# Context projections that stream as many columns as they load, and a first batch of loads held back

## The chip, the cores and the metric

The program runs on all 8 cores of one Trainium2 chip, each with its own quarter of the frames' work; there is no traffic between cores. The metric is the device time in microseconds of the slowest core. Engines: PE (TensorE, matmuls; PEld is its weight load), DVE (VectorE), ACT (ScalarE), POOL (GpSimd), SP (SyncE, which only issues DMAs here). PE's clock is granted by the chip at one of two levels, shown as 0.50 (1.2 GHz) and 1.00 (2.4 GHz).

## What is computed

Two metaformer layers on 32 frames of 56x56 positions and 96 channels. The change touches only the beginning of layer 0:

```python
x = x + _L0_conv_ref(_ln_c(x), ...)       # layer 0, first half
    # in it, per position:
    xt = xt @ w_ft + b_ft                 # temporal context (96 columns) and 3 gates
    ctx_t, gates_t = (xt[..., :C], xt[..., C:])
    xs = x @ w_f + b_f                    # q (96), spatial context (96) and 3 gates
    q, ctx, gates = (xs[..., :C], xs[..., C:2 * C], xs[..., 2 * C:])
    # then depthwise convolutions over 3x3 and 5x5 and over time, gates, w_h, w_ht, w_proj
x = x + _L0_ffn_ref(_ln_t(x), ...)        # fp8-rounded MLP; then layer 1 likewise
```

## The kernel before

Each core works through the stages in order: A (the projections above), B (layer 0's convolutions), C and F (products, projection and layer 0's MLP), G (layer 1's convolution) and the last MLP. Every engine has its own instruction list, written out by hand, and semaphores order them; the helper `turns` writes the loop of each stage.

Stage A runs 28 turns, one per chunk of 112 positions (two image rows) with all 8 frames. A chunk is loaded twice by SP: `load_x(n)` in rows by position (`a_x`, for the deviations) and `load_xc(n)` in rows by channel (`a_xc`, for PE), 336 KB each. DVE takes the moments of `a_x` (`bn_a`, L300), ACT the square root (`sd_a`, L309), and ACT sends the 896 deviations as one more row of `a_xc` by a DMA of its own (`sd_row`, L773), so that the bias is scaled along. One semaphore, `a_xc_in`, counts both `load_xc` and `sd_row` of a buffer (16 each). PE's turn for chunk n is then

- `q(n)` (L533): stationary the weights, 448 columns of the chunk stream;
- `s_ctx(n)` (L539), four products: stationary 112 columns of the chunk (taken with a stride of 8), the 99 columns of `wf[:, C:]` stream;
- `t_ctx(n, h)` (L547), seven products: stationary 128 contiguous columns of the chunk, the 100 columns of `wft` stream.

All of it is float32, and each product shows as two instruction pairs (weight load and matmul) in the trace: 2 + 8 + 14 matmuls in a turn. ACT copies q out (`q_out`, L779) and the spatial context (`s_out`, L785), SP stores q (`store_q`), DVE scales the temporal context out (`rstd_t` L975, `t_out` L980). In turn k DVE does `bn_a(k + 4)` before `t_out(k - 1, 0)`, and `t_ctx(n, 0)` waits for `t_out(n - 1, 0)`: so `t_ctx(1)` needs x of chunk 5. Turns 3 and 6 also hold 12 transposes of the MLP weights.

XBUF, CBUF and QBUF are the numbers of buffers of `a_x`, `a_xc` and `a_q`. `keep_warm` (L513) issues products of the identity with itself, 128 columns stationary and 128 streamed, that nobody reads: `WARM_A` (8) of them ahead of stage A, `WARM_B` (16) behind it.

Of the kernel before, what the change touches and what calls it, by code (L numbers as in the profile page):

```python
# [19 lines left out]
ACT = mybir.ActivationFunctionType  # L20
# [6 lines left out]
C = 96  # L27
T = 8
OWN = 4
W = 56  # L30
R = W // 2
POS = 2 * W
SLABS = R * OWN
HALF = OWN * POS
TP = 128
TPOS = TP // T
# [3 lines left out]
CG = C + 3  # L40
WIDTHS = (0, C + CG, C + 2 * CG + 1, 2 * C + 2 * CG + 1, 3 * C + 2 * CG + 1, 4 * C + 2 * CG + 1)
# [26 lines left out]
def metaformer(nc, x, x_cols, strips, frame_taps, weights, ffn_weights_in, constants, out):  # L68
# [5 lines left out]
    def place(name, shape, dt):  # L74
        size = {F32: 4, F16: 2, FP8: 1}[dt]
        for d in shape[1:]:
            size *= d
        t = nc.alloc_sbuf_tensor_at(name, shape, dt, offset=cursor[0])
        cursor[0] += size + (-size) % 32
        return t  # L80


    spat = place("spat", [POS, SLABS, CG + 1], F32)
# [4 lines left out]
    w_all = place("w_all", [CG + 1, WIDTHS[-1]], F32)  # L88
    wf, wft, wht, wproj = (w_all[0:C + 1, WIDTHS[i]:WIDTHS[i + 1]] for i in (0, 1, 3, 4))
# [36 lines left out]
    p_centre = place("p_centre", [C, C], F32)  # L126
# [8 lines left out]


    cursor[0] = bands_end
    XBUF, CBUF, QBUF = 5, 5, 3
    a_x = place("a_x", [POS, XBUF, T, C], F32)
    a_xc = place("a_xc", [C + 1, CBUF, POS, T], F32)  # L140
    a_q = place("a_q", [C, QBUF, HALF], F32)
# [37 lines left out]
    with ExitStack() as ctx:  # L179
        def sem(name):  # L180
            return ctx.enter_context(nc.semaphore(name))

        ps = ctx.enter_context(nc.psum_tensor("ps", [128, 8, 512], F32))


        A_Q, A_S, A_T, A_W = (0, 2), (1, 3), (4, 5), (6, 7)
# [9 lines left out]
        WARM_A, WARM_B, WARM_C, WARM_G = 8, 16, 4, 20  # L196
# [5 lines left out]
        s_load_a, s_load_f, s_const_in = sem("w_loaded"), sem("ffn_w_loaded"), sem("consts_loaded")  # L202
        s_gate_in, s_tmix_in = sem("gate_scale_loaded"), sem("tmix_loaded")
        s_copied = [[sem(f"strips{i}_copied{j}") for j in range(QUADS // PIECE)] for i in range(len(KINDS))]
        s_id, s_cw, s_centred = sem("identities_made"), sem("w_centred_mm"), sem("w_centred")
# [19 lines left out]
        a_xc_in = [sem(f"a_xc_in{u}") for u in range(CBUF)]  # L225
# [110 lines left out]
        T_PART = ((0, 4), (4, TT))  # L336
# [18 lines left out]
        def _(sp):  # L355
            def load_x(n):

                if n - XBUF + 1 > 0:
                    sp.wait_ge(nA.stats, n - XBUF + 1)
                sp.dma_start(a_slot(n), x[n]).then_inc(a_x_in[n % XBUF], 16)  # L360

            def load_xc(n):

                if n - CBUF + 1 > 0:
                    sp.wait_ge(a_q_mm, n - CBUF + 1)
                    sp.wait_ge(a_s_mm, n - CBUF + 1)
                    sp.wait_ge(a_t_mm, 2 * (n - CBUF + 1))
                sp.dma_start(a_xc[0:C, n % CBUF], x_cols[n]).then_inc(a_xc_in[n % CBUF], 16)
# [63 lines left out]
            load_xc(0)  # L432
            load_x(1)
            load_xc(1)
            load_x(2)
            load_xc(2)
            for l in range(2):
                sp.dma_start(p_ffn[:, l], ffn_weights_in[l][:, 0:FFN_COLS]).then_inc(s_load_f, 16)
            for n in range(3, XBUF):
                load_x(n)  # L440
                load_xc(n)

            def load_tmix(t):

# [56 lines left out]
        @block.tensor  # L501
        def _(pe):

            pe.wait_ge(s_load_a, 16)
            pe.wait_ge(s_id, 2)
            for i, w in enumerate((wf, wft)):
                nc.tensor.matmul(ps[0:C, A_W[i], 0:w.shape[1]], p_centre[:], w[0:C, :], start=True, stop=True).then_inc(s_cw, 1)
            pe.wait_ge(s_const_in, 16)

            def keep_warm(bank, count):  # L510

                for _ in range(count):
                    nc.tensor.matmul(ps[:, bank, 0:TP], ident[:], ident[:], start=True, stop=True)  # L513

            keep_warm(A_T[0], WARM_A)

            def ffn_weights(l):

                if l == 0:
                    pe.wait_ge(s_load_f, 32)  # L520
                if 2 * l > 0:
                    pe.wait_ge(s_quant, 2 * l)
                for m in range(HB):
                    nc.tensor.transpose(ps[0:C, A_W[0], 128 * m:128 * m + 128], p_w1[l][:, m, :], ident[:])
                    mm = nc.tensor.transpose(ps[:, A_W[1], C * m:C * m + C], p_w2[l][:, 128 * m:128 * m + 128], ident[0:C, 0:C])
                mm.then_inc(s_wT, 1)
# [8 lines left out]
            def s_ctx(n):  # L535
                if n - 1 > 0:
                    pe.wait_ge(a_s_out, n - 1)
                for j in range(OWN):
                    mm = nc.tensor.matmul(ps[0:POS, A_S[n % 2], CG * j:CG * j + CG], a_xc[:, n % CBUF, :, j], wf[:, C:C + CG], start=True, stop=True)  # L539
                mm.then_inc(a_s_mm, 1)  # L540

            def t_ctx(n, h):
                if 2 * n + h - 1 > 0:
                    pe.wait_ge(a_t_out, 2 * n + h - 1)
                lo, hi = T_PART[h]
                for b in range(lo, hi):
                    mm = nc.tensor.matmul(ps[:, A_T[h], (CG + 1) * (b - lo):(CG + 1) * (b - lo + 1)],  # L547
                                          a_xc[:, n % CBUF, TPOS * b:TPOS * b + TPOS, :].rearrange("c j t -> c (j t)"), wft[:, :], start=True, stop=True)
                mm.then_inc(a_t_mm, 1)

            def turn(k, a):
                a(q, k)
                a(s_ctx, k)
                a(t_ctx, k, 0)
                a(t_ctx, k, 1)
                if k in (3, 6):
                    ffn_weights(k // 3 - 1)
# [79 lines left out]
            for t in range(OWN):  # L637
                mm = nc.tensor.matmul(ps[0:C, B_T1, OWN * C + t:OWN * C + t + 1], sums[:, :, t], ones[:, 0:1], start=True, stop=True)
# [4 lines left out]
            for t in range(OWN):  # L643
                mm = nc.tensor.matmul(ps[0:CG + 1, B_T1, C * t:C * t + C], g3_cols[:, t, :], wh[0:C, :], start=True, stop=True)
# [105 lines left out]
        def _(act):  # L750
# [30 lines left out]
            def s_out(n):  # L781
                act.wait_ge(a_s_mm, n + 1)
                act.wait_ge(nA.rstd, n + 1)
                for j in range(OWN):
                    op = nc.scalar.activation(spat[:, OWN * n + j, 0:CG], ps[0:POS, A_S[n % 2], CG * j:CG * j + CG], ACT.Copy, scale=spat[:, OWN * n + j, CG:CG + 1])  # L785
                op.then_inc(a_s_out, 1)

            def turn(k, a):
                a(sd_a, k + 3)
                a(q_out, k)  # L790
                a(sd_row, k + 3)
                a(s_out, k)
                if k in (4, 7):
                    ffn_weights((k - 1) // 3 - 1)
# [152 lines left out]
        def _(dve):  # L947
# [19 lines left out]
                dve.wait_ge(nA.sd, n + 1)  # L967
                nc.vector.reciprocal(spat[:, OWN * n:OWN * n + OWN, CG], st_rstd[:, n % nA.depth, 0:OWN]).then_inc(nA.rstd, 1)

            t_bank = lambda h: ps[:, A_T[h], 0:(CG + 1) * (T_PART[h][1] - T_PART[h][0])].rearrange("p (b c) -> p b c", c=CG + 1)  # L970

            def rstd_t(n, h):
                lo, hi = T_PART[h]
# [409 lines left out]
```

## Time and profile before

| | us |
|---|---|
| median of 2 runs | 732.67 (730.15 and 735.19) |
| the profiled execution | 728.43 |
| its span on the slowest core (7) | 726.6 |
| spans of the 8 cores | 717.2 to 726.6 |
| busy on core 7: PE, DVE, ACT, POOL | 659.6, 532.6, 427.2, 350.4 |

The profiled execution is 4.2 us below the median. All rows are of that one execution; a core is named where it isn't core 7. The trace of core 7 has no clock record ahead of stage B, and the views then show 1.00 there.

### The profile page before, as it was taken

The numbers are of one execution on the slowest core, as the hardware profiler recorded it, in microseconds if no ns is written. First come the engines' busy times: TensorE is split into PE (matmuls) and PEld (weight loads), VectorE is DVE, ScalarE is ACT, GpSimd is POOL, SyncE is SP. The second block draws the span as 40 slices with busy tenths as digits, with TensorE's granted clock in tenths as the row PEclk, the third lists the DMA queues.
The fourth block names the chain that finished last, engine by engine and source line by source line (L and its number), as shares of the span: only waits on it lengthen the run. The fifth ranks groups of instructions, "written<-read, shape, count | busy, mean of one in ns | idle before, by whom it ended". The sixth has DMA issues, their size and how long they took to land. (4 is left out here: it accounts for less than half of the span.)

```text
span 726.6 us, 14442 instructions; the slowest of 8 cores (717.2 to 726.6 us)
## 1 busy us (share of the span) xinstructions
PE 659.6 (91%) x4808; PEld 548.4 (75%) x4808; DVE 532.6 (73%) x1496; ACT 427.2 (59%) x877; POOL 350.4 (48%) x424
## 2 busy tenths in 40 slices
PE   4899999999999999999999999999985999576883
PEld 3788888888888888888887787777765999344452
DVE  2433433332269999999999689999996466899996
ACT  1332222222377777877775388888883232398885
POOL 0000000000158878887887147888898666112325
PEclk9999999999999999999999999999997999666557
DMA  9764555456225665445530283222210699002223
GB/s 214 186 162 134 145 151 176 138 164 175 68 80 161 170 177 155 142 115 173 135 92 2 68 212 110 77 68 68 78 29 1 162 253 225 1 20 55 52 57 87
DMA packets 43911, 86.09 MB, mean 118 GB/s; under 512 B 20506, under 2 KB 29146, under 8 KB 43646
## 3 DMA queue, kind: packets, MB, share of 16 engines
q1 hardware_dynamic: 40254, 85.07, 43.0%
q8 instruction: 39, 0.64, 0.4%
q10 hardware_dynamic: 3584, 0.10, 0.3%
q14 instruction: 34, 0.28, 0.1%
HBM read 75.42 MB, written 15.23 MB: 125 GB/s over the span
## 5 line engine op out<-in xcount | busy, mean ns | idle before, releaser
L1266 POOL TENSOR_TENSOR spat<-spat,f_y 112x384 f32<-112x384 f32 x56 | 57.3, 1025 | 76.4 <-DVE f_y L1127 76.4
L1199 POOL MEMSET b_su<- 112x8 f32 x4 | 0.2, 103 | 193.4 <-DVE second L980 193.4
L547 PE MATMUL ps<-w_all,a_xc 97*128 97x100 f32 x392 | 89.7, 422 | 2.4 <-DVE second L980 2.4
L975 DVE RECIPROCAL a_rt<-ps 128x4 f32<-128x4 f32 (+1 forms) x56 | 9.9, 177 | 107.9 <-PE ps L547 107.9
L547 PEld LDWEIGHTS ps<-w_all,a_xc 97*128 97x128 f32 x392 | 86.4, 332 | 2.6 <-DVE second L980 2.6
L673 PEld LDWEIGHTS ps<-w2q,f_h 128*128 128x128 fp8e5 x672 | 41.8, 114 | 53.1 <-issue 28.8
L539 PEld LDWEIGHTS ps<-w_all,a_xc 97*112 97x112 f32 x224 | 51.0, 301 | 29.4 <-issue 29.4
L673 PE MATMUL ps<-w2q,f_h 128*128 128x96 fp8e5 x672 | 48.3, 236 | 23.7 <-ACT f_y L899 19.9
L779 ACT ACTIVATE a_q<-ps 96x448 f32<-96x448 f32 x28 | 15.1, 539 | 90.3 <-PE ps L533 90.3
L602 PE MATMUL ps<-g1s,b_w 112*112 112x108 f32 (+1 forms) x576 | 65.8, 264 | 0.7 <-DVE spat L1043 0.7
L602 PEld LDWEIGHTS ps<-g1s,b_w 112*112 112x112 f32 x576 | 61.7, 178 | 5.7 <-issue 5.7
L1220 POOL TENSOR_TENSOR p1t<-g1t,tgate 64x392 f32<-64x392 f32 x48 | 48.9, 1018 | 32.9 <-ACT g1t L830 18.4
L602 PE MATMUL ps<-g_x,g_w 112*112 112x108 f32 (+1 forms) x576 | 59.6, 267 | 3.2 <-POOL g_x L1296 2.8
L602 PEld LDWEIGHTS ps<-g_x,g_w 112*112 112x112 f32 x576 | 58.8, 182 | 4.1 <-issue 4.0
L885 ACT ACTIVATE f_h<-ps 128x1344 f16<-128x1344 f32 x47 | 60.6, 1289 | 1.3 <-PE ps L664 0.6
L664 PE MATMUL ps<-f_xT,w1q 96*128 96x448 fp8e5 x168 | 54.4, 444 | 3.2 <-ACT f_h L885 2.5
L309 ACT ACTIVATE st_rstd<-stats,cols 112x4 f32<-112x4 f32 (+1 forms) x112 | 31.4, 299 | 41.7 <-DVE stats L300 41.4
L1103 DVE TENSOR_SCALAR f_h<-f_h,b1q 128x448 f16<-128x448 f16 x141 | 53.2, 431 | 0.8 <-ACT f_h L885 0.7
L300 DVE BATCH_NORM_STATS2 stats<-spat 112x6 f32<-112x192 f32 x168 | 52.1, 351 | 1.8 <-POOL spat L1266 0.8
L533 PE MATMUL ps<-a_xc,w_all 97*96 97x448 f32 x56 | 50.5, 991 | 3.1 <-DMA a_xc<-st_rstd 3.1
L1060 DVE TENSOR_TENSOR second<-acct,ps 64x196 f32<-64x196 f32 x96 | 49.4, 515 | 0.7
L539 PE MATMUL ps<-w_all,a_xc 97*112 97x99 f32 x224 | 49.9, 404 | 0.0
(121 smaller groups left out, 1684.4 us busy)
## 6 DMA issues: line engine op xcount, KB each, us to landing
b_w<-strip_copies SPq DMA_DIRECT2D x24, 593.2 KB, 5.7
g_w<-strip_copies SPq DMA_DIRECT2D x24, 593.2 KB, 7.1
b_w<-strip_copies SPq DMA_DIRECT2D x24, 397.2 KB, 5.5
a_x<-in_x SPq DMA_DIRECT2D x28, 336.0 KB, 4.3
a_xc<-in_x_cols SPq DMA_DIRECT2D x28, 336.0 KB, 3.7
q_scratch<-a_q SPq DMA_DIRECT2D x28, 168.0 KB, 3.3
c_q<-q_scratch SPq DMA_DIRECT2D x28, 168.0 KB, 2.3
c_x<-in_x SPq DMA_DIRECT2D x28, 168.0 KB, 2.3
```

Source lines behind the costliest of these rows:

```text
L300: op = nc.vector.bn_stats(stats[:, s.slot + n % s.depth, i, :], src[:, 2 * i:2 * i + 2, :].rearrange("p t c -> p c t"))
L533: nc.tensor.matmul(ps[0:C, A_Q[n % 2], 0:HALF], wf[:, 0:C], a_xc[:, n % CBUF, :, 0:OWN].rearrange("c p t -> c t p"), start=True, stop=True ...
L539: mm = nc.tensor.matmul(ps[0:POS, A_S[n % 2], CG * j:CG * j + CG], a_xc[:, n % CBUF, :, j], wf[:, C:C + CG], start=True, stop=True)
L547: mm = nc.tensor.matmul(ps[:, A_T[h], (CG + 1) * (b - lo):(CG + 1) * (b - lo + 1)], a_xc[:, n % CBUF, TPOS * b:TPOS * b + TPOS, :].rearran ...
L602: mm = nc.tensor.matmul(o[:, lo:hi], w[:, POS * (1 - off):POS * (2 - off)], rhs[:, lo + off * OWN:hi + off * OWN], start=(i == 0), stop=(i ...
L664: mm = nc.tensor.matmul(ps[:, f_bank(l, n) + m, 0:HALF], w1q[l][:, 128 * m:128 * m + 128], f_xT[:, n % DEPTH, :], start=True, stop=True)
L673: mm = nc.tensor.matmul(ps[:, F_Y, C * j:C * j + C], f_h8[:, n % 2, HALF * m + POS * j:HALF * m + POS * j + 128], w2q[l][:, m, :], start=( ...
L885: nc.scalar.activation(h16_slot(l, n), ps[:, f_bank(l, n):f_bank(l, n) + HB, 0:HALF], ACT.Copy).then_inc(sF[l].h16, 1)
L1060: op = nc.vector.tensor_tensor(temp[0:OWNP, :, 2 * p + g], acct[0:OWNP, p % 2, g], ps[OWNP * g:OWNP * g + OWNP, B_TM[p % 2], 0:NT], ALU.add)
L1103: op = nc.vector.tensor_scalar(h16_slot(l, n)[:, m, :], h16_slot(l, n)[:, m, :], b1q[l][:, m:m + 1], 0.0, ALU.add, ALU.max)
L1220: nc.gpsimd.tensor_tensor(p1t[0:OWNP, p % 2], g1t[0:OWNP, p % 2], both(tgate[0:OWNP, 0]), ALU.mult).then_inc(b_p1t, 1)
L1266: nc.gpsimd.tensor_tensor(x_row(n), x_row(n), f_y[:, n % DEPTH], ALU.add).then_inc(sF[l].out, 1)
```

## The change

`s_ctx` streams 112 columns of `w_all` where it streamed 99, and `t_ctx` 128 where it streamed 100; the additional columns are the next ones of `w_all`, and the results are not read. The PSUM places are spread accordingly. Half of the identity products are issued once more behind the centring of the weights, and the first eight ahead of it. SP waits for chunk 0's deviations (`a_xc_in[0]` at 32) before the load of chunk 2, and loads the MLP weights (`p_ffn`) behind chunk 4. `a_x` gets a sixth buffer and `a_q` gives up its third.

```diff
-    XBUF, CBUF, QBUF = 5, 5, 3
+    XBUF, CBUF, QBUF = 6, 5, 2
...
             load_xc(1)
+
+            sp.wait_ge(a_xc_in[0], 32)
             load_x(2)
             load_xc(2)
+            for n in range(3, CBUF):
+                load_x(n)
+                load_xc(n)
             for l in range(2):
                 sp.dma_start(p_ffn[:, l], ffn_weights_in[l][:, 0:FFN_COLS]).then_inc(s_load_f, 16)
-            for n in range(3, XBUF):
+            for n in range(CBUF, XBUF):
                 load_x(n)
-                load_xc(n)
...
+            keep_warm(A_T[0], WARM_A)
             pe.wait_ge(s_load_a, 16)
             pe.wait_ge(s_id, 2)
             for i, w in enumerate((wf, wft)):
...
-            keep_warm(A_T[0], WARM_A)
+            keep_warm(A_T[0], WARM_A // 2)
...
-                    mm = nc.tensor.matmul(ps[0:POS, A_S[n % 2], CG * j:CG * j + CG], a_xc[:, n % CBUF, :, j], wf[:, C:C + CG], start=True, stop=True)
+                    mm = nc.tensor.matmul(ps[0:POS, A_S[n % 2], POS * j:POS * j + POS], a_xc[:, n % CBUF, :, j], w_all[0:C + 1, C:C + POS], start=True, stop=True)
...
-                    mm = nc.tensor.matmul(ps[:, A_T[h], (CG + 1) * (b - lo):(CG + 1) * (b - lo + 1)],
-                                          a_xc[:, n % CBUF, TPOS * b:TPOS * b + TPOS, :].rearrange("c j t -> c (j t)"), wft[:, :], start=True, stop=True)
+                    mm = nc.tensor.matmul(ps[:, A_T[h], TP * (b - lo):TP * (b - lo + 1)],
+                                          a_xc[:, n % CBUF, TPOS * b:TPOS * b + TPOS, :].rearrange("c j t -> c (j t)"), w_all[0:C + 1, WIDTHS[1]:WIDTHS[1] + TP], start=True, stop=True)
```

SP's list before, from the load of chunk 2 on (its columns: line, what is written and read, elements):

```order
L360 DMA a_x<-in_x 112x768
L368 DMA a_xc<-in_x_cols 96x896
L438 DMA p_ffn<-in_f 128x771 x2
L360 DMA a_x<-in_x 112x768
L368 DMA a_xc<-in_x_cols 96x896
L360 DMA a_x<-in_x 112x768
L368 DMA a_xc<-in_x_cols 96x896
L360 DMA a_x<-in_x 112x768 [waits a_stats] x2
```

and now:

```order
L360 DMA a_x<-in_x 112x768 [waits a_xc_in0]
L368 DMA a_xc<-in_x_cols 96x896
L360 DMA a_x<-in_x 112x768
L368 DMA a_xc<-in_x_cols 96x896
L360 DMA a_x<-in_x 112x768
L368 DMA a_xc<-in_x_cols 96x896
L443 DMA p_ffn<-in_f 128x771 x2
L360 DMA a_x<-in_x 112x768
L360 DMA a_x<-in_x 112x768 [waits a_stats] x2
```

The whole list behind chunk 1 now stands behind one wait, and the MLP weights stand between chunk 4 and the x of chunk 5. The bytes ahead of chunk 5's x are the same as before.

PE's list before, from its start to the end of turn 0:

```order
L507 MATMUL ps<-w_all,p_centre 96x195
L507 MATMUL ps<-w_all,p_centre 96x100
L513 MATMUL ps<-consts 128x128 x8
L533 MATMUL ps<-a_xc,w_all 96x448
L539 MATMUL ps<-w_all,a_xc 112x99 x4
L547 MATMUL ps<-w_all,a_xc 128x100 x7
```

and now:

```order
L513 MATMUL ps<-consts 128x128 x8
L519 MATMUL ps<-w_all,p_centre 96x195
L519 MATMUL ps<-w_all,p_centre 96x100
L513 MATMUL ps<-consts 128x128 x4
L538 MATMUL ps<-a_xc,w_all 96x448
L544 MATMUL ps<-w_all,a_xc 112x112 x4
L552 MATMUL ps<-w_all,a_xc 128x128 x7
```

Eight identity products moved ahead of the centring, four more stand behind it, and the products of a turn are as many as before, with 112 and 128 columns.

## Rows read from the trace of the kernel before

**Rows 1.** Span and mean granted clock, cores 2 and 7.

```profile
core 2: 717.2 us, clock 0.825
...
core 7: 726.6 us, clock 0.932
```

**Rows 2.** Stretches: length, busy PE PEld DVE ACT POOL (instructions), clock, DMA, GB/s. Cores 2, 7, 5.

```profile
66.30:86.80 20.50, 20.50 (x109) 15.92 (x108) 10.07 (x45) 8.47 (x29) 0.00 (x0) 1.00 0.66 188
...
66.30:86.80 20.50, 20.50 (x83) 17.35 (x83) 7.77 (x36) 7.19 (x25) 0.00 (x0) 1.00 0.53 153
...
60.00:100.00 40.00, 40.00 (x160) 33.70 (x160) 15.29 (x67) 12.00 (x41) 0.00 (x0) 0.50 0.51 142
```

**Rows 3.** Timeline of PE, core 7, turns 1 to 3: start, length, what.

```profile
27.33 3.31 PE L547 MATMUL ps<-w_all,a_xc 97*128 97x100 f32 x14 [2.36 <-DVE second L980]
30.43 1.80 PE L533 MATMUL ps<-a_xc,w_all 97*96 97x448 f32 x2
...
33.62 3.20 PE L547 MATMUL ps<-w_all,a_xc 97*128 97x100 f32 x14
36.62 1.80 PE L533 MATMUL ps<-a_xc,w_all 97*96 97x448 f32 x2
```

**Rows 4.** Timeline of PE, core 2, where its clock stood at 1.00 and fell.

```profile
65.79 1.71 PE L539 MATMUL ps<-w_all,a_xc 97*112 97x99 f32 x8
67.34 1.73 PE L547 MATMUL ps<-w_all,a_xc 97*128 97x100 f32 x14
68.90 1.77 PE L533 MATMUL ps<-a_xc,w_all 97*96 97x448 f32 x2
70.49 1.71 PE L539 MATMUL ps<-w_all,a_xc 97*112 97x99 f32 x8
...
84.59 1.71 PE L539 MATMUL ps<-w_all,a_xc 97*112 97x99 f32 x8
86.14 2.66 PE L547 MATMUL ps<-w_all,a_xc 97*128 97x100 f32 x14
```

**Rows 5.** Groups of core 2 by shape: stretch 66.3 to 86.1, then 90 to 180.

```profile
L547 PE MATMUL ps<-w_all,a_xc 97*128 97x100 f32 x56 | 6.9, 275 | 0.0
...
L547 PE MATMUL ps<-w_all,a_xc 97*128 97x100 f32 x204 | 46.7, 422 | 0.0
```

**Rows 6.** The identity products behind stage A, ns min/median/max: core 7, then core 2.

```profile
L513 PE MATMUL ps<-consts x32: 274/421/467, 193.5 to 199.2; 128*128 128x128 f32 x32
...
L513 PE MATMUL ps<-consts x32: 275/275/467, 187.6 to 191.8; 128*128 128x128 f32 x32
```

**Rows 7.** End of stage A on PE: core 7, then core 2.

```profile
193.52 5.98 PE L513 MATMUL ps<-consts 128*128 128x128 f32 x32
199.33 1.59 PE L562 MATMUL ps<-second,consts 128*128 128x392 f32 x2
...
187.58 4.50 PE L513 MATMUL ps<-consts 128*128 128x128 f32 x32
191.91 1.59 PE L562 MATMUL ps<-second,consts 128*128 128x392 f32 x2
```

**Rows 8.** Timeline of core 7's start: chunk 0's deviations, chunks 2 and 5.

```profile
6.23 0.59 ACTq L773 DMA_DIRECT2D a_xc<-st_rstd  x1
...
13.50 1.15 DVE L300 BATCH_NORM_STATS2 stats<-a_x 112x6 f32<-112x192 f32 x4 [1.41 <-DMA a_x<-in_x]
...
15.27 1.91 PE L533 MATMUL ps<-a_xc,w_all 97*96 97x448 f32 x2 [3.11 <-DMA a_xc<-st_rstd]
...
25.65 1.15 DVE L300 BATCH_NORM_STATS2 stats<-a_x 112x6 f32<-112x192 f32 x4 [1.88 <-DMA a_x<-in_x]
26.72 0.55 DVE L980 TENSOR_TENSOR second<-ps,a_rt 128x396 f32<-128x396 f32 x1
```

**Rows 9.** Issue to landing: of the deviations' DMA (L773), then medians of the page.

```profile
DMA to landing us min/median/max: 2.7/3.8/9.2
...
a_x<-in_x SPq DMA_DIRECT2D x28, 336.0 KB, 4.3
...
q_scratch<-a_q SPq DMA_DIRECT2D x28, 168.0 KB, 3.3
```

More of the change, by code:

```diff
@@ L502, in _ @@
         def _(pe):
[L504 to L507, printed above, removed]
             pe.wait_ge(s_const_in, 16)
@@ L515, in _ @@
             keep_warm(A_T[0], WARM_A)
+            pe.wait_ge(s_load_a, 16)
+            pe.wait_ge(s_id, 2)
+            for i, w in enumerate((wf, wft)):
+                nc.tensor.matmul(ps[0:C, A_W[i], 0:w.shape[1]], p_centre[:], w[0:C, :], start=True, stop=True).then_inc(s_cw, 1)
+            keep_warm(A_T[0], WARM_A // 2)
             def ffn_weights(l):
@@ L784, in s_out @@
                 for j in range(OWN):
-                    op = nc.scalar.activation(spat[:, OWN * n + j, 0:CG], ps[0:POS, A_S[n % 2], CG * j:CG * j + CG], ACT.Copy, scale=spat[:, OWN * n + j, CG:CG + 1])
+                    op = nc.scalar.activation(spat[:, OWN * n + j, 0:CG], ps[0:POS, A_S[n % 2], POS * j:POS * j + CG], ACT.Copy, scale=spat[:, OWN * n + j, CG:CG + 1])
                 op.then_inc(a_s_out, 1)
@@ L968, in rstd_a @@
                 nc.vector.reciprocal(spat[:, OWN * n:OWN * n + OWN, CG], st_rstd[:, n % nA.depth, 0:OWN]).then_inc(nA.rstd, 1)
-            t_bank = lambda h: ps[:, A_T[h], 0:(CG + 1) * (T_PART[h][1] - T_PART[h][0])].rearrange("p (b c) -> p b c", c=CG + 1)
+            t_bank = lambda h: ps[:, A_T[h], 0:TP * (T_PART[h][1] - T_PART[h][0])].rearrange("p (b c) -> p b c", c=TP)
             def rstd_t(n, h):
```

## Prediction

> **What bounds the kernel now.** I read the spans of the cores first, then the stretches of stage A, then PE's timeline in it. The time is that of the slowest core, core 7 with 726.6 us; core 2 is 9.4 us shorter [rows 1]. Core 2 also starts stage B earlier: its first product behind the identity products stands at 191.91, core 7's at 199.33, 7.4 us later [rows 7]. So what a core saves in stage A reaches its end, and stage A is where to look.
>
> In stage A PE is busy all the time: 40.00 of 40.00 us, and no engine beside it is busy for more than half (DVE 15.29, ACT 12.00) [rows 2]. On core 5 that stretch ran at 0.50, 1.2 GHz, without a pause. The views give 1.00 for core 7, but there its record is missing; the pace tells the level. In the same 20.5 us core 7 issued 83 matmuls and core 2 109 [rows 2]. Core 7 took 6.19 us for a turn (q at 30.43 to q at 36.62) [rows 3], core 2 4.70 us (s_ctx at 65.79 to s_ctx at 70.49) [rows 4]. So core 7 ran at 1.2 GHz, and core 2 for these 20.5 us at 2.4 GHz. Where the turn is shorter is in t_ctx alone: 14 matmuls in 3.00 us (33.62 to 36.62, 214 ns each) against 1.56 us (67.34 to 68.90, 111 ns each) [rows 3, 4]. q and s_ctx together take 3.19 us at 1.2 GHz (30.43 to 33.62) and 3.14 us at 2.4 GHz (1.59 and 1.55) [rows 3, 4]: they read the chunk with a stride, and the clock gives them nothing.
>
> **What more columns cost on PE.** A t_ctx matmul loads 128 columns and streams 100; an identity product loads 128 and streams 128. They last the same: 422 and 421 ns at 1.2 GHz, 275 and 275 ns at 2.4 GHz [rows 5, 6]. So the weight load sets the pitch, and 28 more streamed columns are hidden beside it. For s_ctx, 112 streamed beside a load of 112 with a stride, I take the same answer, as its 1.55 us do not move with the clock. Price: nothing. If that cover were not there, the price is the share of the pitch: 28/128 of 3.00 us and 13/112 of 1.57 us (half of the 3.14 above), 0.66 + 0.18 = 0.84 us a turn.
>
> The Trainium skill, "TensorE: Matmul & The Clock Gate", section "Back-to-back issue gap", gives an isolated gap that grows with the streamed columns alone; by it the change would cost those 0.84 us a turn at 1.2 GHz. The 422 and 421 ns of rows 5 and 6 speak against it here.
>
> **What they give.** The clock fell on core 2 with no wait of PE: q, then s_ctx at 84.59, and the t_ctx at 86.14 already took 2.66 us where it had taken 1.73 [rows 4]. It fell after the products that, at 2.4 GHz, leave the array without columns for most of their pitch. And it rose in the identity products behind stage A, which stream as many columns as they load: on core 2 soon (median 275), on core 7 at the end of the 32 (minimum 274) [rows 6]. While t_ctx streams 100 columns in the time that 128 need, no such rise came on core 5 [rows 2]. After the change t_ctx has the identity products' shape, and s_ctx nearly. I therefore expect the rise in stage A soon after PE has its chunks, and that the clock then mostly stays, since s_ctx adds columns just where it fell.
>
> The same page of the Trainium skill, section "Part 1: The HAM clock gate", says that half rate is the idle default and sustained work releases it. Taken as "PE busy", the rule has nothing to improve here, and the change would leave the level; rows 2 show PE busy throughout at 0.50, so busy time alone did not release it. That is rival A below.
>
> The sum, for core 7. From t_ctx(1) at 27.33 to the identity products at 193.52 it is 166.2 us [rows 3, 7]: 3.10 for t_ctx(1), 26 turns of 6.19 (160.9), and 2.2 for the MLP weights' transposes. At 2.4 GHz: 1.56 + 26 x 4.70 + 2.2 = 126.0. **Gain 40.2 us** if all of it ran so.
>
> Not all will. PE stands still before t_ctx(1), so it begins there at 1.2 GHz; core 7's identity products needed most of their 5.8 us to see the rise [rows 6, 7]. I take 4 us at the slow pace: 4 x (1 - 4.70/6.19) = **1.0 us lost**, bounds 0.4 and 1.5. Core 2 held the level for 20.5 us; were that so still, six falls in 122 us at 1.0 us each are 6 us. With 13 more columns in s_ctx I take a third, **2.0 us lost**, bounds 0 and 6.
>
> Behind stage A the 32 identity matmuls stand ahead of the first product of stage B: 5.81 us on core 7, 4.33 on core 2 [rows 7]. At 111 ns each they take 3.6: **gain 2.2 us**, at least 1.5.
>
> **The loads.** SP now waits until chunk 0's deviations have landed, with chunk 2 and everything later behind that wait. Their DMA was issued at 6.23 and PE went on at 15.27, when it landed [rows 8]: about 9 us, the longest of its kind (9.2; the shortest took 2.7) [rows 9]. So the wait ends between 8.9 and 15.4. PE's q(0) comes earlier by up to some 2.5 us. But nobody is served by that: t_ctx(1) waits for t_out(0), which stands behind bn_a(5) on DVE: chunk 5's x came at 25.65, t_out at 26.72, t_ctx(1) at 27.33 [rows 3, 8]. Chunk 5's x has the same bytes ahead of it as before, and they now start later. Chunk 2 came at 13.50 [rows 8]; after the wait it comes about 4 us after the release (a load's median is 4.3) [rows 9]. If the release is early, the loads queue behind chunk 1 without a gap and nothing shifts; at the latest it is 15.4 + 4.0 - 13.5 = 5.9 us. I take a release at about 13.0, when chunk 1's loads are out, between the two: 13.0 + 3.9 - 13.5 = **3.4 us lost**, bounds 0 and 5.9.
>
> Later in the stage the loads do not bind: at 2.4 GHz core 2 moved 188 GB/s at a DMA share of 0.66 with PE never waiting [rows 2]. The sixth x buffer gives one turn more of lead. With two q buffers q_out(n) waits for the store of n - 2, which was issued nearly two turns (9.4 us) earlier and lands in 3.3 [rows 9]; nothing, unless DMA queues grow past 6 us. The identity products ahead of and behind the centring lie in PE's wait for the deviations (it had 3.11 us left there [rows 8]) and in the wait for x of chunk 5; nothing.
>
> Sum: -40.2 + 1.0 + 2.0 - 2.2 + 3.4 = -36.0 us. From the profiled execution's 728.4: 692.4 us. That execution lies 4.2 us under the median of the runs, so I put the time between, at **694 us**.
>
> **Rivals.**
> A. The columns are free and the clock does not move. Then only the held loads remain, at t_ctx(1): 728.4 + 3.4 = 731.8, slower than before. This decides if the clock gives back less than 3.4 us, that is if fewer than 2.3 turns (1.49 us each) run at 2.4 GHz. For it: cores 5 and 7 show no rise while PE was busy throughout [rows 2]. Against it: core 2's stretch, and the shape of the identity products. 9%.
> B. The streamed columns add to the pitch instead of hiding, and the clock stays: 26 x 0.84 = 22, 728.4 + 22 + 3.4 = 753.8. Against it rows 5 and 6. 3%.
> C. The clock rises and falls at nearly every turn, since q is unchanged and s_ctx still leaves the array waiting for its load. Half of the gain: 728.4 - 20.1 - 1.1 + 3.4 = 710.6, 712 against the median. For it: the fall on core 2 without a wait [rows 4]. 12%.
>
> **How the numbers follow.** The forecast has 75%; a per cent is left for what I do not see. Its own bounds: best, no fall, early release and rise, 728.4 - 40.2 - 2.2 + 0.4 = 686.4; worst, 728.4 - 40.2 - 1.5 + 1.5 + 6 + 5.9 = 700.1, with the 4.2 us 704. The range reaches on to C, 686 to 712, and leaves out A, B and some of C's tail. Two per cent of 732.67 is 14.7 us, about what a measurement of this kernel tells from no change: faster than 718 are the forecast and C, 87%; A is within it, with what is left 10%; B is slower, 3%.
>
> **What would show it.** Granted clock 1.00 on most cores from about 35 us to stage B; t_ctx matmuls near 275 ns with 128 columns, s_ctx as before; turns of 4.7 us; t_ctx(1) at about 30.7 with a longer wait for DVE than 2.36; stage B's first product at about 163 on core 7. Wrong would be: turns of 6.2 us at 0.50 (A), turns of 7 us (B), a clock between 0.6 and 0.9 with t_ctx groups of both durations (C), or PE waiting for a_xc in the middle of the stage.

## The result and the profile after

The changed kernel takes 694.43 us (692.86 and 696.01) against 732.67: ratio 0.9478, interval 0.931 to 0.9646. Timed once more beside the experiments e5 to e7 it gave 693.52 us against 729.90, 0.9502 (0.9476 to 0.9527). Medians count every run; the ratios compare only runs in the faster of the two states that a program on all cores shows. The profiled execution took 696.01 us. Spans by core, core 7's the second longest now:

```profile
core 2: 694.2 us, clock 0.911
...
core 5: 682.9 us, clock 0.919
...
core 7: 694.0 us, clock 0.904
```

Against [rows 1] the mean clock of core 2 went from 0.825 to 0.911. Core 7's 0.932 of before can't be compared, since its record of stage A was missing. The stretches of stage A on core 7 (length, busy time and instructions of PE, PEld, DVE, ACT, POOL, clock, DMA share, GB/s):

```profile
31.00:44.00 13.00, 13.00 (x53) 10.90 (x52) 5.12 (x22) 3.56 (x12) 0.00 (x0) 0.50 0.58 156
46.00:150.00 104.00, 104.00 (x535) 79.31 (x534) 47.88 (x193) 40.06 (x134) 0.00 (x0) 1.00 0.73 201
```

The clock stood at 1.00 for the whole of 46 to 150 us, where core 5 had 0.50 between 60 and 100 us before [rows 2], and PE never waited in it. The first turns on core 7 still ran at 0.50. PE's timeline on core 7 shows where that ended, and the end of the stage:

```profile
28.79 3.35 PE L552 MATMUL ps<-w_all,a_xc 97*128 97x128 f32 x14 [6.90 <-DVE second L985]
31.93 1.80 PE L538 MATMUL ps<-a_xc,w_all 97*96 97x448 f32 x2
...
38.17 1.80 PE L538 MATMUL ps<-a_xc,w_all 97*96 97x448 f32 x2
...
44.40 0.42 PE L529 MATMUL ps<-consts,p_ffn 128*96 128x128 f32 x1
...
44.77 0.31 PE L529 MATMUL ps<-consts,p_ffn 128*96 128x128 f32 x1
...
49.93 1.77 PE L538 MATMUL ps<-a_xc,w_all 97*96 97x448 f32 x2
...
54.65 1.77 PE L538 MATMUL ps<-a_xc,w_all 97*96 97x448 f32 x2
...
159.08 3.74 PE L513 MATMUL ps<-consts 128*128 128x128 f32 x32
162.65 1.59 PE L567 MATMUL ps<-second,consts 128*128 128x392 f32 x2
```

A turn takes 6.24 us (31.93 to 38.17) and then 4.72 us (49.93 to 54.65), against 6.19 [rows 3] and 4.70 [rows 4]. On core 7 the rise falls among the transposes of turn 3: the same instruction goes from 0.42 to 0.31 us. The cores differ in this: cores 3 and 5 had a mean clock of 0.95 and 0.90 already between 32 and 37 us, some 4 us behind their t_ctx(1), and the other six rose between 38 and 49 us. The groups by shape on core 7, from 46 to 150 us and then from 31.2 to 44.5 us (behind the bars: busy us and mean ns, then idle us):

```profile
L552 PE MATMUL ps<-w_all,a_xc 97*128 97x128 f32 x308 | 38.3, 276 | 0.0
L544 PE MATMUL ps<-w_all,a_xc 97*112 97x112 f32 x176 | 37.8, 357 | 0.0
...
L552 PE MATMUL ps<-w_all,a_xc 97*128 97x128 f32 x33 | 7.7, 423 | 0.0
L544 PE MATMUL ps<-w_all,a_xc 97*112 97x112 f32 x16 | 3.6, 404 | 0.0
```

With 128 columns t_ctx takes 276 and 423 ns, with 100 it took 275 and 422 [rows 5]: the added columns are all but free at both levels, as the whole turn grew by 0.05 and 0.02 us.

Where core 7's time went, from these rows and [rows 1, 3, 7]:

| stretch of core 7 | before | after | |
|---|---|---|---|
| start to t_ctx(1) | 27.33 | 28.79 | +1.46 |
| t_ctx(1) to the identity products | 166.19 | 130.29 | -35.90 |
| identity products | 5.81 | 3.57 | -2.24 |
| first product of stage B to the end | 527.3 | 531.4 | +4.1 |
| span | 726.6 | 694.0 | -32.6 |

The start on core 7, SP's load of chunk 2, q(0), and DVE at the x of chunks 2 and 5:

```profile
11.51 0.31 SPq L360 DMA_DIRECT2D a_x<-in_x  x1
...
12.23 1.80 PE L538 MATMUL ps<-a_xc,w_all 97*96 97x448 f32 x2 [1.10 <-DVE w_all L967]
...
15.66 1.15 DVE L300 BATCH_NORM_STATS2 stats<-a_x 112x6 f32<-112x192 f32 x4 [3.57 <-DMA a_x<-in_x]
...
27.11 1.15 DVE L300 BATCH_NORM_STATS2 stats<-a_x 112x6 f32<-112x192 f32 x4 [4.43 <-DMA a_x<-in_x]
28.18 0.55 DVE L985 TENSOR_TENSOR second<-ps,a_rt 128x396 f32<-128x396 f32 x1
```

q(0) came 3 us earlier than at 15.27 [rows 8], chunk 5's x 1.5 us later than at 25.65, and t_ctx(1) follows chunk 5, not q(0).

The last 4.1 us lie behind the change. The stretch 360 to 410 us, where stage B ends and C begins, on cores 2, 5 and 7, and last the same stretch of core 7 before, counted from stage B's first product:

```profile
360.00:410.00 50.00, 47.62 (x365) 39.23 (x363) 36.29 (x85) 26.01 (x48) 17.30 (x20) 0.83 0.47 125
...
360.00:410.00 50.00, 47.88 (x443) 39.24 (x442) 42.62 (x105) 33.85 (x61) 23.19 (x28) 1.00 0.53 138
...
360.00:410.00 50.00, 46.76 (x395) 38.66 (x396) 39.98 (x96) 29.50 (x52) 20.51 (x24) 0.93 0.50 130
...
396.70:446.70 50.00, 47.00 (x415) 38.72 (x414) 41.11 (x100) 30.72 (x55) 21.96 (x26) 0.97 0.50 134
```

Core 5 kept 1.00 through it and core 2 had 0.83, with 443 and 365 matmuls issued. The clock fell there before too, on every core but core 2; core 7 had 0.97 and 415 matmuls where it now had 0.93 and 395. From stage B's first product to the end the eight cores took 525.3 to 528.0 us before (mean 526.8) and 523.2 to 532.0 now (mean 527.7): the mean hardly moved, the spread grew, and the slowest sets the time.

### The profile page after: what moved, and what is told of

Read it like the earlier page. It is cut to its first block and busy times, and to the rows that moved or that the text cites. A ratio compares the mean times of both kernels' runs of the same rounds, so it can differ in the third digit from the quotient of the medians.

```text
span 694.2 us, 14459 instructions; the slowest of 8 cores (682.9 to 694.2 us)
## 1 busy us (share of the span) xinstructions
PE 622.7 (90%) x4816; PEld 510.0 (73%) x4816; DVE 531.7 (77%) x1496; ACT 427.0 (62%) x877; POOL 351.3 (51%) x424
## 5 line engine op out<-in xcount | busy, mean ns | idle before, releaser
L552 PE MATMUL ps<-w_all,a_xc 97*128 97x128 f32 x392 | 53.3, 292 | 9.0 <-DVE second L985 9.0
L552 PEld LDWEIGHTS ps<-w_all,a_xc 97*128 97x128 f32 x392 | 50.8, 208 | 9.1 <-DVE second L985 9.1
L669 PE MATMUL ps<-f_xT,w1q 96*128 96x448 fp8e5 x168 | 51.4, 423 | 3.9 <-ACT f_h L890 2.8
L1231 POOL TENSOR_TENSOR p2t<-g2t,tgate 64x392 f32<-64x392 f32 x48 | 48.8, 1017 | 0.0
```

The lines of the kernel that those rows point to most:

```text
L552: mm = nc.tensor.matmul(ps[:, A_T[h], TP * (b - lo):TP * (b - lo + 1)], a_xc[:, n % CBUF, TPOS * b:TPOS * b + TPOS, :].rearrange("c j t -> ...
L669: mm = nc.tensor.matmul(ps[:, f_bank(l, n) + m, 0:HALF], w1q[l][:, 128 * m:128 * m + 128], f_xT[:, n % DEPTH, :], start=True, stop=True)
```

## The experiments

Theory: the wider streams raise the clock in stage A, and that is the whole gain. Rivals: the held loads, the buffers or the identity products carry it; one of the two streams is enough; the transposes bring the rise. All ratios are to the kernel before, on the same chip.

**e1_columns_only**: the kernel before with the wider products of s_ctx and t_ctx alone (and the PSUM places that they need).

```diff
-    ... a_xc[:, n % CBUF, :, j], wf[:, C:C + CG], ...
+    ... a_xc[:, n % CBUF, :, j], w_all[0:C + 1, C:C + POS], ...
-    ... .rearrange("c j t -> c (j t)"), wft[:, :], ...
+    ... .rearrange("c j t -> c (j t)"), w_all[0:C + 1, WIDTHS[1]:WIDTHS[1] + TP], ...
```

> The kernel before with the wider streams of s_ctx (112) and t_ctx (128) alone; loads, buffers and identity products as before. Theory (the columns raise the clock, and nothing else gains): granted clock 1.00 from some 10 to 20 us after t_ctx(1) to stage B, turns of 4.7 us, t_ctx(1) at 27.3 as before, stage B's first product near 161 us, the time at 0.94 to 0.955 of before. Rival (the held loads, the buffers or the identity products carry the gain): the clock stays at 0.50, turns of 6.2 us, the time within 1% of before.

Measured: 692.49 us, 0.9476 (0.9426 to 0.9526), the ratio of the whole change.

**e2_all_but_columns**: the changed kernel with these lines undone.

> The changed kernel with 99 and 100 columns streamed again; the held loads, the buffers and the moved identity products stay. Theory: clock 0.50 in most of stage A, turns of 6.2 us, t_ctx(1) 1 to 2 us later than the 27.3 of before, the time at 1.00 to 1.005 of before. Rival (the loads carry the gain): 0.95 to 0.96 of before.

Measured: 733.54 us, 1.0035 (1.0 to 1.007): no gain; that the excess is the price of the held loads is likely, but its interval reaches 1.

**e4_s_only**: the changed kernel with t_ctx back at 100 columns.

> The changed kernel with s_ctx at 112 columns and t_ctx back at 100. Theory (t_ctx, which at 1.2 GHz streams 100 columns in the time of 128, is what keeps the level down): no rise on most cores, turns of 6.2 us, the time at 0.99 to 1.005 of before. Rival (s_ctx is what matters): 0.95 to 0.96 of before.

Measured: 731.37 us, 1.0023 (0.9994 to 1.0052). The slowest core of e1 (core 1), of e2 (core 3) and of e4 (core 6), 50 to 150 us, one fence each:

```profile
50.00:150.00 100.00, 100.00 (x514) 76.03 (x512) 46.32 (x186) 37.78 (x127) 0.00 (x0) 1.00 0.74 204
```

```profile
50.00:150.00 100.00, 100.00 (x400) 82.58 (x399) 39.27 (x161) 30.44 (x103) 0.00 (x0) 0.54 0.54 153
```

```profile
50.00:150.00 100.00, 100.00 (x391) 83.17 (x390) 37.55 (x153) 29.59 (x100) 0.00 (x0) 0.50 0.54 149
```

PE is busy 100 of 100 us in all three; the clock is 1.00, 0.54 and 0.50, and the matmuls issued 514, 400 and 391. The loads and buffers carry nothing, and s_ctx's columns alone nothing that the time of the slowest core shows. Single cores did gain from them: in eight of the ten runs of e4 at least one core ended below 711 us (18 of 80 spans, the shortest 684.8), and none did in e2 (shortest 714.1) or in the 41 runs of the kernel before (shortest 711.1).

**e3_t_only**: the changed kernel with s_ctx back at 99 columns.

> The changed kernel with t_ctx at 128 columns and s_ctx back at 99. Theory (s_ctx's columns are what keeps the level, since before it fell behind q and s_ctx): the clock rises and falls again in stage A, mean 0.65 to 0.9 between 50 and 150 us, the time at 0.955 to 0.98 of before. Rival (t_ctx alone does it, since q and s_ctx do not gain from the clock): 1.00 throughout, the time that of the changed kernel, 0.948.

Measured: 717.79 us, 0.982 (0.9769 to 0.9872), a little above the bounds of the theory, which its interval reaches; spans from 692.5 (core 6) to 713.7 (core 5). Core 5, 60 to 110 and 110 to 150 us, then core 0, 80 to 112 and 114 to 143 us, and PE's timeline of core 0 at a fall:

```profile
60.00:110.00 50.00, 50.00 (x243) 38.76 (x242) 23.80 (x99) 18.28 (x62) 0.00 (x0) 0.88 0.69 191
110.00:150.00 40.00, 40.00 (x168) 32.47 (x166) 16.03 (x63) 12.25 (x42) 0.00 (x0) 0.64 0.53 152
...
80.00:112.00 32.00, 32.00 (x126) 26.76 (x126) 12.31 (x49) 8.89 (x30) 0.00 (x0) 0.50 0.58 167
114.00:143.00 29.00, 29.00 (x149) 22.15 (x149) 13.75 (x54) 11.21 (x37) 0.00 (x0) 1.00 0.62 167
```

```profile
75.25 1.77 PE L538 MATMUL ps<-a_xc,w_all 97*96 97x448 f32 x2
76.83 1.71 PE L544 MATMUL ps<-w_all,a_xc 97*112 97x99 f32 x8
78.38 2.87 PE L552 MATMUL ps<-w_all,a_xc 97*128 97x128 f32 x14
```

The clock rose, and fell again without a wait, just behind q and s_ctx, as in [rows 4]. On core 0 it rose once more between 112 and 114 us, where nothing but the products of the turns runs. So t_ctx's columns can bring the level, and s_ctx's 13 columns keep it: with both there was no fall between 46 and 150 us on core 7.

**e5_no_hold**: `sp.wait_ge(a_xc_in[0], 32)` taken out of the changed kernel.

> The changed kernel without SP's wait for chunk 0's deviations; everything else as changed. Theory (the held loads cost time, since t_ctx(1) waits for chunk 5's x and nobody is served by an early q(0)): q(0) back near 15.5, t_ctx(1) 1 to 2 us earlier than in the changed kernel, the time 1 to 2 us below it. Rival (the wait pays, as q(0) and the clock come earlier): 1 to 3 us above it.

Measured: 0.9462 (0.9443 to 0.9481), beside the changed kernel's 0.9502 (0.9476 to 0.9527) on that chip, some 3 us less where 1 to 2 were expected. The two intervals just meet, but the traces part clearly: stage B's first product stood at 159.5 to 161.5 us on the eight cores, and at 162.2 to 163.5 in the changed kernel. PE's longest waits on core 7 up to 40 us (us in total, times, longest):

```profile
PE ps L537 <- DMA a_xc<-st_rstd: 5.3, 1, 5.3
...
PE ps L551 <- DVE second L984: 1.5, 1, 1.5
```

The wait for the deviations is back at 5.3 us, but the one in front of t_ctx(1) is 1.5 us, where the changed kernel had 6.65 on core 7 of that chip: t_ctx(1) began at 26.95 instead of 28.05. The hold moves a wait and adds to it.

**e6_x5_first**: chunk 5's x ahead of the MLP weights.

```diff
+            for n in range(CBUF, XBUF):
+                load_x(n)
             for l in range(2):
                 sp.dma_start(p_ffn[:, l], ffn_weights_in[l][:, 0:FFN_COLS]).then_inc(s_load_f, 16)
-            for n in range(CBUF, XBUF):
-                load_x(n)
```

> The changed kernel with chunk 5's x loaded ahead of the MLP weights. Theory (t_ctx(1) waits for these 771 KB ahead of chunk 5's x): t_ctx(1) 2.5 to 3.5 us earlier, the time 2 to 4 us below the changed kernel. Rival (another load binds then, or the rise of the clock comes when it came and eats it): within 1 us of the changed kernel.

Measured: 0.9454 (0.9427 to 0.9482), 3.5 us under the changed kernel by the ratios; again the intervals just meet. t_ctx(1) began at 24.2 to 26.2 us on the eight cores, in the changed kernel on that chip at 28.0 to 29.3, as the theory had it. Core 6, the slowest:

```profile
25.64 3.35 PE L552 MATMUL ps<-w_all,a_xc 97*128 97x128 f32 x14 [3.85 <-DVE second L985]
```

**e7_s128**: s_ctx streams 128 columns beside its load of 112 (`w_all[0:C + 1, C:C + TP]`, places `TP * j`).

> The changed kernel with s_ctx streaming 128 columns beside its load of 112. Theory (more streamed columns bring the rise earlier, and at 2.4 GHz the load with its stride still covers them): rise within 7 us of t_ctx(1), s_ctx as long as before at 2.4 GHz, the time 2 to 3 us below the changed kernel. Rival (128 streamed beside 112 loaded are paid): s_ctx about 16 columns longer at either level, 0.1 to 0.2 us a turn, the time 2 to 5 us above it.

Measured: 0.9451 (0.9425 to 0.9476), 3.7 us under, where 2 to 3 were expected. Groups by shape of s_ctx: core 0 from 60 to 150 us, core 6 from 31 to 44 us:

```profile
L544 PE MATMUL ps<-w_all,a_xc 97*112 97x128 f32 x152 | 33.0, 360 | 0.0
...
L544 PE MATMUL ps<-w_all,a_xc 97*112 97x128 f32 x16 | 3.8, 414 | 0.0
```

At 2.4 GHz s_ctx took 360 ns against 357, covered; at 1.2 GHz 414 against 404, paid in part: s_ctx's eight took 1.69 us there instead of 1.60. Seven cores rose between 36 and 40 us, where the changed kernel on that chip rose between 44 and 48; core 2 did by the s_ctx of turn 3, ahead of the transposes and 10 us behind t_ctx(1), where 7 were expected.

**e10_late_transposes**: the MLP weights' transposes in turns 9 and 12 (`if k in (9, 12)` on PE, `(10, 13)` on ACT).

> The changed kernel with the MLP weights' transposes in turns 9 and 12 where they stood in 3 and 6. The rise came in or just behind turn 3 in most profiles so far. Theory (the wider streams alone bring the rise, in their own time): it comes between 32 and 50 us as before, the time within 2 us of the changed kernel. Rival (the transposes bring it, the wider streams only keep it): rise near 80 us, some 36 us later at 0.24 lost each, the time 7 to 9 us above the changed kernel, about 0.96 of before.

Measured: 701.72 us, 0.9599 (0.9538 to 0.9661), spans from 683.0 to 705.4. The slowest core, 7, on PE:

```profile
71.10 1.80 PE L544 MATMUL ps<-w_all,a_xc 97*112 97x112 f32 x8
72.70 3.22 PE L552 MATMUL ps<-w_all,a_xc 97*128 97x128 f32 x14
...
77.33 1.72 PE L544 MATMUL ps<-w_all,a_xc 97*112 97x112 f32 x8
78.89 1.74 PE L552 MATMUL ps<-w_all,a_xc 97*128 97x128 f32 x14
80.46 0.27 PE L529 MATMUL ps<-consts,p_ffn 128*96 128x128 f32 x1
```

The time is the rival's, its mechanism only in part. Five cores (0 and 2 to 5) rose before 53 us, with no transposes near; cores 1 and 7 rose at about 77 us, ahead of the transposes at 80.46 on core 7; core 6 rose only behind its own, which ended at 83.4. The streams can bring the rise by themselves, but at a moment that differs from core to core; with transposes in turn 3 the late ones come there.

Transposes bring a rise with narrow streams too. Core 0 of the kernel before, from the last transpose of turn 3 on:

```profile
43.13 0.37 PE L525 MATMUL ps<-consts,p_ffn 96*128 96x96 f32 x1
...
46.45 1.73 PE L547 MATMUL ps<-w_all,a_xc 97*128 97x100 f32 x14
...
55.85 3.12 PE L547 MATMUL ps<-w_all,a_xc 97*128 97x100 f32 x14
```

Core 2's rise [rows 4] stands in the same way behind the transposes of turn 6, the last of which began at 64.02. Between t_ctx(1) and the identity products the clock records of before (core 7 has none there), e2 and e4, all with 100 columns in t_ctx, have no rise but such ones, on two or three cores each, and each was lost again after 10 to 21 us. What the wider streams add is that every core rises and stays.

**e8_warm_wait**: the changed kernel with 16 identity products ahead of t_ctx(1).

```diff
             def t_ctx(n, h):
+                if n == 1 and h == 0:
+                    keep_warm(A_W[1], 16)
```

> The changed kernel with 16 more identity products in front of t_ctx(1), in PE's wait for chunk 5's x. Theory (the standstill there is what has the clock low for the next turns): rise before or at t_ctx(1) on most cores, the time 2.5 to 4 us below the changed kernel. Rival (the identity products at 1.2 GHz overrun the wait, and q and s_ctx let the clock fall again): t_ctx(1) later by 0 to 2 us and the rise still near 44 us, the time 0 to 2 us above it.

Measured: 694.98 us, 0.9513 (0.9474 to 0.9552): nothing against the changed kernel's 0.9502 on another chip. Core 4, the slowest, then core 5:

```profile
21.57 4.31 PE L513 MATMUL ps<-consts 128*128 128x128 f32 x32
30.89 3.36 PE L554 MATMUL ps<-w_all,a_xc 97*128 97x128 f32 x14 [5.00 <-DVE second L987]
...
21.67 5.52 PE L513 MATMUL ps<-consts 128*128 128x128 f32 x32
29.21 1.83 PE L554 MATMUL ps<-w_all,a_xc 97*128 97x128 f32 x14 [2.02 <-DVE second L987]
```

Core 5 waited 2.02 us behind them and its t_ctx(1) ran at 2.4 GHz (1.83 us); core 4 waited 5.00 us and had fallen again (3.36). Four cores (0, 1, 3, 5) kept the level and began stage B at 157.4 to 158.7 us; the other four lost it and began at 161.9 to 165.1. The slowest core gained nothing, so neither did the time.

**e9_x5_s128_nohold**: the edits of e5, e6 and e7 together.

> The three edits together that each came out below the changed kernel: no wait of SP, chunk 5's x ahead of the MLP weights, s_ctx streaming 128 columns. Theory (each price is its own: 1.5 to 2 us, 3 us at t_ctx(1), 2 us of earlier rise): t_ctx(1) near 23.5 us, rise within 10 us of it, stage B's first product near 155 us, the time 0.936 to 0.943 of before. Rival (they share one wait, and the later stages give it back): 0.943 to 0.947.

Measured: 688.0 us, 0.9413 (0.9374 to 0.9452), the fastest of all, clear of the changed kernel's 0.9476 to 0.9527 on another chip. That is 6.5 us by the ratios, where the three edits one by one gave 10 in sum: they share a part. Core 1, its slowest:

```profile
20.21 2.93 PE L551 MATMUL ps<-w_all,a_xc 97*128 97x128 f32 x14
22.98 1.77 PE L537 MATMUL ps<-a_xc,w_all 97*96 97x448 f32 x2
...
26.15 1.73 PE L551 MATMUL ps<-w_all,a_xc 97*128 97x128 f32 x14
27.71 1.77 PE L537 MATMUL ps<-a_xc,w_all 97*96 97x448 f32 x2
```

There is no wait in front of t_ctx(1) any more, and turn 1 already takes 4.73 us. t_ctx(1) itself stands at 26.15, later than the 23.5 expected: now PE's own turn 0, which waits for the deviations, is ahead of it. So the time lies in the theory's range by another path: the rise came ahead of t_ctx(1), in the t_ctx of turn 0 on this core.

## Why the prediction came out, point by point

**What bounds the kernel; the level behind the missing record.** Right: the pace of a turn told it, and only t_ctx gained from the clock (turn 4.72 us, forecast 4.70).

**The added columns cost nothing.** Right within 0.05 us a turn: t_ctx 423 and 276 ns against 422 and 275, s_ctx 404 and 357 against 404 and 359. Of the 0.84 us a turn of rival B nothing beyond these 0.05 was paid.

**They raise the clock.** Right, by e1, e2 and e4. That they mostly keep it was right for both streams together; e3 shows s_ctx's part in it. The prediction did not see that the rise of core 2 in its rows came behind transposes.

**How soon, and how often it falls.** Both terms were mis-sized, in opposite directions. The rise was put 4 us behind t_ctx(1), 1.0 us lost. Cores 3 and 5 did so; on core 7 it came 15.6 us behind it (28.79 to about 44.4). That is t_ctx(1) at 3.14 instead of 1.57 and two turns at 6.24 instead of 4.72: 4.6 us lost. The falls were put at 2.0 us lost; none was seen on core 7, 0. The two together cost 4.6 where 3.0 was forecast; that stage B's first product stood at 162.65, where about 163 was forecast, is luck, since the start was cheaper by about as much (next point). The identity products behind stage A were the wrong measure for the rise; that a turn has q and s_ctx in it, and they have not, may be why, but no run tests it.

**The held loads.** Too dear: 1.46 us at t_ctx(1) on core 7, forecast 3.4. The release came at 11.5 (SP's next load at 11.51), not at 13.0. That the hold costs and does not pay was right: e5 is some 3 us faster without it, and began stage B earlier on every core.

**The identity products behind stage A.** 2.24 us, forecast 2.2.

**That a saving in stage A reaches the end.** On the mean of the cores, but on each only within some us: core 7 gave 4.1 back behind it (531.4 against 527.3), core 5, of the same trace, gained 3.9 there (523.2 against 527.1). This term was not in the sum. The profiled execution went from 728.43 to 696.01, 32.4 us, where the sum had 36.0; the medians of six and eleven runs on another chip lie 36.4 apart. That the median of two runs came out at 694.43 beside a forecast of 694 is therefore in part luck: terms that missed in opposite directions, and two runs 3.2 us apart. I have not tried what parts the cores behind stage B; that the clock fell there on some cores and not on others is seen, its cause is open.

**Rivals.** The clock of A is what e2 and e4 had, at 733.54 and 731.37 us; C is what e3 did, with a smaller gain than half; B did not occur.

## What to carry to other kernels

Where PE is busy all the time and still at 1.2 GHz, compare the columns that it streams with those that it loads: streaming unread columns up to the loaded count cost next to nothing here and took 5% off the time. Check the level by the pace of a known instruction when a clock row and the instruction counts disagree. Look for what the first starved product waits for before holding loads back for another one.

## What the runs showed of the hardware

The products that read the chunk with a stride hardly gained from the clock: s_ctx's eight took 1.57 us at 1.2 GHz and 1.55 at 2.4 GHz, q's two 1.62 and 1.59. t_ctx's fourteen, which read it contiguously, took 3.00 and 1.56. No run takes the stride apart from the other differences of these products. And 2.02 us without work kept the granted level where 5.00 us lost it, on two cores of one run (e8).
